# A one-hot embedding lookup on TensorE taken 512 samples at a time from the third pair on, in a DLRM top tower

## The edit

From pair 2 on, most lookups handle the samples of two pairs at once: five tables (4 to 8) take an even pair with the odd pair behind it, four tables (0 to 3) take an even pair with the odd pair ahead of it, so a part of each is looked up a pair early. The sums for the later pair go into slots of `features` that were padding; odd pairs use slots 5 to 31 and even pairs 0 to 26. A matmul of such a lookup has 512 columns, and one block of its one-hot matrix takes twice the room, so that the three buffers hold 5, 4 and 4 blocks: lookups are cut into chunks of 3 to 5 blocks, and the ring goes by chunks. The tenth field is looked up for pairs 2, 3 and 4 (before: 1 and 2), so its table is split into the two parts one pair later. Samples come in the order of `features`, and ids are loaded by lookup into five places. The loop over pairs is unrolled. The third lookup of pair 1 goes to a bank of its own.

In units of one block of 256 samples (two matmuls of 256 columns, or half of two of 512), the lookups made ahead of pairs 0 to 7 are 78, 88, 88, 78, 78, 78, 78, 78 before, and 78, 78, 130, 92, 84, 72, 84, 36 after.

```diff
@@ -35,7 +35,7 @@
 SLOT_PITCH = 32
 TILE, PAIR = 128, 256
 PAIRS = BATCH // PAIR
-EXTRA_PAIRS = (1, 2)
+EXTRA_PAIRS = (2, 3, 4)
 J = 4
 GROUPS = TILE // J
 
@@ -50,7 +50,20 @@
 KT_MAX = max(KTS)
 ONEHOT_SLOTS = 3
 
-ID_PARTS = ((0, 1), (1, 3), (3, 6), (6, 10))
+SLOT_BLOCKS = KTS[0:ONEHOT_SLOTS]
+
+
+
+EVEN_FIRST, ODD_FIRST = (4, 5, 6, 7, 8), (0, 1, 2, 3)
+SHIFT = 5
+
+
+EXTRA_AT = len(ODD_FIRST)
+DENSE_AT = EXTRA_AT + 1
+GATHERED_AT = DENSE_AT + 1
+EVEN_FIRST_AT = GATHERED_AT + NGATHER - 1
+TABLE_AT = {k: n for n, k in enumerate(ODD_FIRST)} | {k: EVEN_FIRST_AT + n for n, k in enumerate(EVEN_FIRST)} | {
+    K1H: EXTRA_AT}
 
...
+
+
+
+LOOKUPS = (
+    [(k, (0,)) for k in range(K1H)],
+    [(k, (1,)) for k in range(K1H)],
+    [(k, (2, 3)) for k in EVEN_FIRST] + [(k, (2,)) for k in ODD_FIRST] + [(K1H, (2,))],
+    [(k, (4, 3)) for k in ODD_FIRST] + [(K1H, (4, 3))],
+    [(k, (4, 5)) for k in EVEN_FIRST],
+    [(k, (6, 5)) for k in ODD_FIRST],
+    [(k, (6, 7)) for k in EVEN_FIRST],
+    [(k, (7,)) for k in ODD_FIRST],
+)
...
 def lookups(s):
-    return K1H + is_extra(s)
+    return len(LOOKUPS[s])
 
 
 def lookups_before(s):
-    return K1H * s + extras_before(s)
+    return sum(lookups(p) for p in range(s))
+
+
+def plan_chunks():
+
+    chunks = []
+    for s, made in enumerate(LOOKUPS):
+        for i, (k, pairs) in enumerate(made):
+            begin = 0
+            while begin < KTS[k]:
+                room = [SLOT_BLOCKS[(len(chunks) + n) % ONEHOT_SLOTS] // len(pairs) for n in range(ONEHOT_SLOTS)]
+                left = KTS[k] - begin
+                count = next(n for n in range(1, 2 * ONEHOT_SLOTS) if sum((room * 2)[:n]) >= left)
+                size = min(room[0], -(-left // count))
+                chunks.append((s, i, begin, begin + size))
+                begin += size
+    return chunks
+
+
+CHUNKS = plan_chunks()
+
+
+def chunks_of(s, i):
+    return [c for c, chunk in enumerate(CHUNKS) if chunk[0:2] == (s, i)]
+
+
+def chunks_of_pair(s):
+    return [c for c, chunk in enumerate(CHUNKS) if chunk[0] == s]
+
...
+def groups_after(s, i):
+
+    late = groups(s) - lookups(s)
+    return range(max(i + late, 0) if i else 0, max(i + late + 1, 0))
+
+
+def first_slot(s):
+    return SHIFT * (s % 2)
 
 
 def groups(s):
@@ -131,8 +222,8 @@
                          for k in range(NTABLES)]
         table_lo = [sbuf(f"table_lo{k}", [128, KTS[k], D], f32r) for k in range(NTABLES)]
         table_hi = [sbuf(f"table_hi{k}", [128, KTS[k], D], f32r) for k in range(NTABLES)]
-        onehot = [sbuf(f"onehot{i}", [128, KTS[i], PAIR], f32r) for i in range(ONEHOT_SLOTS)]
-        ids = sbuf("ids", [128, NTABLES * PAIR], i16)
+        onehot = [sbuf(f"onehot{i}", [128, SLOT_BLOCKS[i] * PAIR], f32r) for i in range(ONEHOT_SLOTS)]
+        ids = sbuf("ids", [128, ID_PLACES * ID_COLS], i16)
         row_idx = sbuf("row_idx", [128, sum(KT_OF)], i32)
         ident = sbuf("ident", [128, 128], f32)
...
-        def lookup_bank(k):
-            return x_bank[k % 2] if k < K1H else g_bank[0]
+        def lookup_sums(s, i):
+
+
+            if (s, i) == (1, EARLY):
+                return t_bank[TBANKS - 1][:, 0:PAIR // TILE, :].rearrange("d f p -> d (f p)")
+            bank = g_bank[0] if in_gram_bank(s, i) else x_bank[i % 2]
+            return bank[:, 0:PAIR * len(LOOKUPS[s][i][1])]
+
+        def in_gram_bank(s, i):
+            return i == lookups(s) - 1 and lookups(s) % 2 == 0
+
+        def onehot_block(c, kt):
+            s, i, begin, end = CHUNKS[c]
+            width = PAIR * len(LOOKUPS[s][i][1])
+            return onehot[c % ONEHOT_SLOTS][0:KROWS, width * (kt - begin):width * (kt - begin + 1)]
...
+            def load_ids(n):
+                if n >= ID_PLACES:
+                    s, _, end = ID_LOADS[n - ID_PLACES]
+                    sp.wait_ge(onehot_made, chunks_of(s, end - 1)[-1] + 1)
+                begin = sum(load_width(m) for m in range(n))
+                place, width = ID_COLS * (n % ID_PLACES), load_width(n)
+                sp.dma_start(ids[:, place:place + width], ids_onehot[0:1, begin:begin + width].broadcast_to([128, width])
+                             ).then_inc(ids_loaded[n % ID_PLACES], 16)
...
+            def step(s):
+                if s > 0:
...
-                if load_more:
-
-                    sp.wait_ge(dense_placed, next_pair)
-                    load_dense_feature(next_pair)
-                    sp.wait_ge(onehot_made, onehots)
-                    load_all_ids(next_pair)
-
-            for pair in range(EXTRA_PAIRS[-1] + 1):
-                step(pair, pair == 0, True)
-            with sp.Fori(EXTRA_PAIRS[-1] + 1, PAIRS - 2) as s:
-                step(s, False, True)
-            step(PAIRS - 2, False, False)
+                if s > 0:
+                    sp.wait_ge(h1_summed, M1 * s)
+                load_dense(s)
+                if s + 2 < PAIRS:
+                    sp.wait_ge(dense_placed, s + 2)
+                    load_dense_feature(s + 2)
+                    load_ids_of(s + 2)
...
+            def make_onehot(c):
+                s, i, begin, end = CHUNKS[c]
+                k, pairs = LOOKUPS[s][i]
+                width, blocks_made = PAIR * len(pairs), end - begin
+                load, col, end_col = ids_at(s, i)
+                dve.wait_ge(ids_loaded[load % ID_PLACES], 16 * (load // ID_PLACES + 1))
+                if c >= ONEHOT_SLOTS:
+                    dve.wait_ge(chunk_multiplied, c - ONEHOT_SLOTS + 1)
                 dve.tensor_tensor(
-                    onehot[k % ONEHOT_SLOTS][0:KROWS, :, :],
-                    ids[0:KROWS, PAIR * k:PAIR * (k + 1)].unsqueeze(1).broadcast_to([KROWS, KTS[k], PAIR]),
-                    numbers(KTS[k]).unsqueeze(2).broadcast_to([KROWS, KTS[k], PAIR]),
+                    onehot[c % ONEHOT_SLOTS][0:KROWS, 0:blocks_made * width].rearrange("p (t c) -> p t c", c=width),
+                    ids[0:KROWS, col:end_col].unsqueeze(1).broadcast_to([KROWS, blocks_made, width]),
+                    numbers(KTS[k])[:, begin:end].unsqueeze(2).broadcast_to([KROWS, blocks_made, width]),
                     ALU.is_equal).then_inc(onehot_made, 1)
 
...
+            def step(s):
+                first, last = s == 0, s == PAIRS - 1
+                coming = [] if last else chunks_of_pair(s + 1)
+                begin, end = (EARLY, 2 * EARLY) if first else (0, ONEHOT_SLOTS)
                 copy_blocks(s, 0, first)
-                if not last:
-                    begin, end = (EARLY, 2 * EARLY) if first else (0, ONEHOT_SLOTS)
-                    for k in range(begin, end):
-                        make_onehot(s + 1, k, False)
+                for c in coming[begin:end]:
+                    make_onehot(c)
                 if not first:
                     multiply_outputs(s - 1)
                 copy_blocks(s, 1, first)
...
-                        if first and k == 5:
-                            split_table(K1H)
+                for n, c in enumerate(coming[end:]):
+                    make_onehot(c)
+                    if s + 1 == EXTRA_PAIRS[0] and n == 3:
+                        split_table(K1H)
                 if first:
...
-            def copy_lookup(s, k):
-                act.wait_ge(lookup_done, lookups_before(s) + k + 1)
-                act.activation(slot(1 + NGATHER + k if k < K1H else NGATHER), in_order(lookup_bank(k)[:, 0:PAIR]),
+            def copy_lookup(s, i):
+                k, pairs = LOOKUPS[s][i]
+                slots = features[:, :, :, :].rearrange("d u p f -> d f (u p)")
+                at = TABLE_AT[k] + first_slot(pairs[0])
+                act.wait_ge(chunk_multiplied, chunks_of(s, i)[-1] + 1)
+                act.activation(slots[:, at:at + SHIFT * len(pairs) - SHIFT + 1:SHIFT, :],
+                               lookup_sums(s, i).rearrange("d (h c) -> d h c", c=PAIR),
                                ACT.Copy).then_inc(lookup_copied, 1)
...
-            def look_up(s, k, first):
-                pe.wait_ge(onehot_made, lookups_before(s) + k + 1)
-                if first:
+            def look_up(s, i):
+                k, pairs = LOOKUPS[s][i]
+                sums = lookup_sums(s, i)
+                if s == 0 or (k == K1H and s == EXTRA_PAIRS[0]):
                     pe.wait_ge(table_split, parts_split(k))
-                if k == K1H:
-                    if s == EXTRA_PAIRS[0]:
-                        pe.wait_ge(table_split, parts_split(K1H))
+                if in_gram_bank(s, i):
                     pe.wait_ge(gram_copied[0], 2 * GBANKS * s)
                     pe.wait_ge(gram_copied[1], 2 * GBANKS * s)
-                elif k >= 2:
-                    pe.wait_ge(lookup_copied, lookups_before(s) + k - 1)
-                for kt in range(KTS[k]):
-                    for part, table in enumerate((table_hi[k], table_lo[k])):
-                        last_mm = pe.matmul(lookup_bank(k)[:, 0:PAIR], table[0:KROWS, kt, :],
```

(174 more changed lines are left out.)

27 lines of the change are left out of this document (6 added, 21 removed).

## The computation

```python
# 2048 samples, 26 fields, 128 values per embedding row
e = jnp.stack([tbl_f[ids[:, f]] for f in range(26)], axis=1)       # [2048, 26, 128]
combined = jnp.concatenate([dense_output[:, None, :], e], axis=1)  # [2048, 27, 128]
interactions = jnp.einsum('bfd,bgd->bfg', combined, combined)
z = jnp.concatenate([dense_output, interactions[:, iu, ju]], axis=1)  # pairs above the diagonal
h = jnp.concatenate([z, dense_output], axis=1)
h = jnp.maximum(h @ W_top1 + b_top1, 0.0)    # 607 -> 512
h = jnp.maximum(h @ W_top2 + b_top2, 0.0)    # 512 -> 256
y = h @ W_top3                               # 256 -> 1
```

## Where the time went without the edit

| what | value |
|---|---|
| time, median of 3 | 366.8 us (366.75 to 367.41) |
| the profiled execution's own time | 366.85 us |
| its span | 365.0 us |
| PE (matmul) busy | 348.2 us, 95% |
| DVE busy | 247.4 us, 68% |
| ACT busy | 185.5 us, 51% |
| POOL busy | 255.9 us, 70% |
| PE in the chain that ended last | 84% of the span |
| DVE in that chain | 11% of the span |
| largest part of the chain | PE x_bank L637, 35% |
| granted TensorE clock, mean | 1.0 |

### Its profile

The page is one execution under the profiler, slowest core; times in us unless marked ns, Lnnn a source line. Parts: engine busy times, 40 slices in busy tenths (PEclk is TensorE's granted clock), DMA queues, the critical chain, the costliest instruction groups (busy, mean ns, idle before and its releaser), DMA issues.

```text
span 365.0 us, 9932 instructions
## 1 busy us (share of the span) xinstructions
PE 348.2 (95%) x4090; PEld 323.9 (89%) x4090; DVE 247.4 (68%) x245; ACT 185.5 (51%) x383; POOL 255.9 (70%) x276
## 2 busy tenths in 40 slices
PE   6886798999999999999999999999999999999997
PEld 5776688998899988998899988998899988998886
DVE  6999978939589294956669294956669294963130
ACT  1898547355534545444644545444643545444553
POOL 5777777777777777777777777777777777777020
DMA  5992743342242422442233411532233421422110
GB/s 182 371 343 79 230 125 89 89 124 59 53 121 60 124 52 61 123 111 66 57 92 85 129 51 51 129 86 87 55 91 84 124 55 50 108 58 54 41 25 2
DMA packets 21366, 36.29 MB, mean 99 GB/s; under 512 B 6856, under 2 KB 13466, under 8 KB 21338
## 3 DMA queue, kind: packets, MB, share of 16 engines
q0 software_dynamic: 8704, 17.62, 18.5%
q1 hardware_dynamic: 12634, 18.27, 16.1%
HBM read 32.72 MB, written 0.01 MB: 90 GB/s over the span
## 4 chain that ended last, share of the span: by engine, by line
PE 84%; DVE 11%; issue 2%; DMA 1%; ACT 1%; SPq 0%; DVEq 0%
PE x_bank L637 35%; PE g_bank L679 15%; PE x_bank L710 11%; DVE onehot L430 8%; PE t_bank L653 8%; PE x_bank L725 7%; PE x_bank L698 4%; DVE table_lo L418 3%; PE g_bank L637 1%; PE t_bank L725 1%; DMA row_idx<-row_index 1%; PE x_bank L731 1%; DVE blocks L444 1%; PE g_bank L710 1%; ACT blocks L526 0%
## 5 line engine op out<-in xcount | busy, mean ns | idle before, releaser
L390 POOL DMA_INDIRECT rows<-tbl,index x268 | 253.3, 945 | 83.6 <-issue 79.5
L430 DVE TENSOR_TENSOR onehot<-ids,row_number 128x2048 fp32r<-128x2048 int16 (+1 forms) x74 | 178.6, 2468 | 17.2 <-PE x_bank L637 16.9
L637 PE MATMUL x_bank<-onehot,table_hi 128*128 128x256 f32 x624 | 154.8, 289 | 8.2 <-issue 4.4
L637 PE MATMUL x_bank<-onehot,table_lo 128*128 128x256 f32 x624 | 151.3, 283 | 0.0
L637 PEld LDWEIGHTS x_bank<-onehot,table_hi 128*128 128x128 f32 x624 | 119.3, 191 | 12.9 <-issue 12.0
L637 PEld LDWEIGHTS x_bank<-onehot,table_lo 128*128 128x128 f32 x624 | 119.6, 192 | 0.0
L562 ACT ACTIVATE features<-x_bank 128x256 f32<-128x256 f32 x72 | 45.7, 635 | 85.7 <-PE x_bank L637 79.5
L444 DVE COPY blocks<-g_bank 26x208 f32<-26x208 f32 x128 | 46.6, 364 | 56.3 <-PE g_bank L679 51.7
L679 PEld LDWEIGHTS g_bank<-features 128*58 128x58 f32 x2048 | 57.6, 133 | 9.3 <-issue 4.3
L679 PE MATMUL g_bank<-features 128*58 128x52 f32 x2048 | 61.3, 217 | 2.6 <-ACT features L514 1.5
L526 ACT ACTIVATE blocks<-g_bank 26x208 f32<-26x208 f32 x128 | 43.2, 337 | 24.2 <-PE g_bank L679 21.3
(11 more groups left out here) (44 smaller groups left out, 125.9 us busy)
## 6 DMA issues: line engine op xcount, KB each, us to landing
rows<-tbl,index POOLq DMA_INDIRECT x268
table_raw<-tbl SPq DMA_DIRECT2D x6, 512.0 KB, 11.5
table_raw<-tbl SPq DMA_DIRECT2D x4, 640.0 KB, 12.4
ids<-ids_onehot SPq DMA_DIRECT2D x8, 256.0 KB, 3.9
ids<-ids_onehot SPq DMA_DIRECT2D x8, 192.0 KB, 3.6
ids<-ids_onehot SPq DMA_DIRECT2D x8, 128.0 KB, 3.2
dense_feature<-dense_t SPq DMA_DIRECT2D x8, 128.0 KB, 2.6
dense<-dense_t SPq DMA_DIRECT2D x8, 128.0 KB, 2.4
```

What stands on the lines that cost most here:

```text
L390: pool.indirect_dma_start(out=rows[u][:, n, :], out_offset=None, in_=tables[GATHER_FIELDS[n]], in_offset=bass.IndirectOffsetOnAxis(ap=inde ...
L430: dve.tensor_tensor(onehot[k % ONEHOT_SLOTS][0:KROWS, :, :], ids[0:KROWS, PAIR * k:PAIR * (k + 1)].unsqueeze(1).broadcast_to([KROWS, KTS[k ...
L637: last_mm = pe.matmul(lookup_bank(k)[:, 0:PAIR], table[0:KROWS, kt, :], onehot[k % ONEHOT_SLOTS][0:KROWS, kt, :], start=kt + part == 0, st ...
```

## Expected

The prediction took TensorE to bound the lookup phases before, with DVE becoming the slower engine ahead of pairs 2 and 3. Its differences by phase were summed to about -3.5, so 363.3 us, 8 in 10 between 359.0 and 367.0.

## On the chip

Slower: a run takes 0.71% more time than it did.

| | before | after |
|---|---|---|
| time, median | 366.8 us | 369.75 us (369.58 to 369.81) |
| ratio, 95% interval | | 1.0071 [1.0058, 1.0083] |
| span of the profiled execution | 365.0 us | 367.9 us |
| PE busy | 348.2 us | 349.4 us |
| DVE busy | 247.4 us | 250.9 us |

A forecast was written before the change was run, and what follows sets the result against it.

The forecast's parts named there:

- the phases of pairs 4 and 6: Lookup phases ahead of pairs 4 and 6: forecast to shorten by 0.6 us each.
- gathered rows in step 1: Gathers: forecast only to fit into the short last step, POOL being busy 16.12 of 21.30 us a phase; no step 1 term.
- at the start: Ahead of pair 1: 10 units, the table split and one wait fewer, forecast at -4 us.
- +11 us for pair 2: Phase ahead of pair 2: 106 units of DVE after the first chunk, split, chunk starts and tail, about 35 against 23.9 us.
- +3 for pair 3: Phase ahead of pair 3: DVE again sets the length, 24.5 us against 21.3.
- -2 for pair 5: Phase ahead of pair 5: forecast to shorten by 2 us, without working.
- -10 for pair 7: Phase ahead of pair 7: 42 units fewer at 0.240 us each, forecast at -10 us.
- VectorE at 0.275 us a unit: One-hot work in the lookup phases: DVE makes a unit in 0.275 us, slower than TensorE now uses one up.
- the length of a wide matmul: Lookup matmuls on TensorE: 512 columns take about 0.215 us, so 416 matmuls save 10 us.
- The rival named in the prediction: 512 columns take twice 0.120 us, DVE stalls ahead of pairs 2, 3, 5 add 5 us: 368.5 us; slower given 0.13.

## Afterwards

### Why the prediction was wrong

The prediction was 363.3 us, faster by 1%; measured were 369.75 us, slower by 0.7%.

**The main cause of the slowdown is where the tenth field went.** With it back in pairs 1 and 2 and all wide lookups kept, the kernel took 364.5 us, ratio 0.9929 to the kernel before, against 1.0071 with the change whole. The change moved it from pairs 1 and 2 to pairs 2, 3 and 4, which adds one lookup in all (10 units of two 256-column matmuls). It put the split of the tenth table into the lookup phase ahead of pair 2, where VectorE is later than TensorE, and 20 units into that ahead of pair 3, where VectorE is later only because of them. (A lookup phase runs from the last feature product of a step to the first L710 instruction behind the lookups of the next pair.) With the tenth field looked up in pairs 3 and 4 alone, and so no lookup added, the kernel took 367.91 us: of the 5.2 us between 364.5 and 369.75, 3.4 go to the place and 1.8 to the additional lookup. Halving VectorE's one-hot work from pair 2 on brought the changed kernel to 365.0 us, so that VectorE's lateness cost about 4.8 us of its 369.75; 4.5 us of it show in the phases of pairs 2 and 3.

**Where the forecast missed.** The prediction summed the differences by phase. Its miss of 6.45 us is 2.6 us in the phases of pairs 4 and 6 (the wide matmul), 2.5 in that of pair 2, 0.9 for gathered rows in step 1, 0.5 for pair 3 and 0.3 for pair 7, less 0.5 at the start and 0.2 for pair 5. The last 0.3 us are its addition: the terms as they stand come to -3.2 us, not -3.5.

**Right: the work of the phases is uneven, and VectorE becomes the later engine in two of them.** The prediction gave +11 us for pair 2, +3 for pair 3, -2 for pair 5 and -10 for pair 7. The traces show +13.5, +3.5, -2.2 and -9.7. The -2 for pair 5 came near by luck: no working was given, and the forecast's own 0.216 us a unit would have made it -3.2 (72 units against 78 at 0.240). The prediction took VectorE at 0.275 us a unit, and the changed kernel's timeline shows 0.278 (21.67 us for 78 units). The Trainium skill, in "VectorE: DVE Perf Modes", section on the TRN2 errata, puts an fp32 tensor_tensor add of N elements at (N + 151) / 0.96 ns; for 2048 elements that is 2291 ns, and the trace before has 2280 ns as the median of the 74 one-hot instructions (comparisons, int16 in and fp32r out), 48 of which have 2048 elements: it agrees within 0.5%.

**Wrong: the length of a wide matmul.** The prediction estimated 0.215 us for 512 columns, on the grounds that an L710 instruction (layer 1, plain fp32, 256 columns) took 0.215 and that the change of weights would hide behind a longer stream. The wide matmuls came every 0.227 us:

```profile
240.91 0.39 PE L719 MATMUL x_bank<-onehot,table_lo 128*128 128x512 f32 x1
241.14 0.39 PE L719 MATMUL x_bank<-onehot,table_hi 128*128 128x512 f32 x1
241.37 0.39 PE L719 MATMUL x_bank<-onehot,table_lo 128*128 128x512 f32 x1
241.59 0.39 PE L719 MATMUL x_bank<-onehot,table_hi 128*128 128x512 f32 x1
```

512 columns at 2.4 GHz are 213 ns, 256 are 107; both widths carry 13 ns more (227 and 120), so nothing was hidden by the longer stream. At 0.013 us each 416 wide matmuls save 5.4 us and not 10, and only where TensorE sets the end: with every wide matmul cut in two the kernel was slower by 2.8 us, not more. The phases of pairs 4 and 6, forecast at -0.6 us each, came out at +0.6 and +0.8. In the chain of waits these are the lookups for pair 4 before the change, 78 units in 18.90 us (the transposes between them are left out here and below):

```profile
184.08 10.74 PE x_bank L637 x88
195.26 1.92 PE x_bank L637 x16
197.62 2.40 PE x_bank L637 x20
200.45 1.92 PE x_bank L637 x16
202.80 1.92 PE x_bank L637 x16
```

and with it, 84 units in 19.60 us, or 0.233 a unit:

```profile
197.44 7.49 PE x_bank L719 x32
205.37 4.54 PE x_bank L719 x20
210.35 3.70 PE x_bank L719 x16
214.49 3.87 PE x_bank L719 x16
```

The forecast's 0.216 would have made 18.1 of it. The two phases are 2.6 us of the miss. The Trainium skill, in "TensorE: Matmul & The Clock Gate", section "Back-to-back issue gap", gives N / 2.4 + 2.5 ns for the isolated gap at full clock, which would be 215.8 ns here; the trace, of a stream in which every matmul loads its weights, has 227, and the measurement decides.

**Wrong: the phase of pair 2, +11 us forecast and +13.5 measured.** The forecast added up VectorE's one-hot work (29 us), the split (1.6), the starts of its chunks (1) and a tail of TensorE behind VectorE (2), and called it 35; the terms make 33.6. In the trace the phase is 37.6 us: 2.7 before VectorE's first chunk, 29.5 of one-hot work with all starts of chunks in it, 2.0 for the split with its gap, and a tail of 3.5. So the terms that fell short are the beginning, in which VectorE waited 1.89 us for TensorE to free the first buffer of the ring, and the tail. The tail is long because the handover is not at VectorE's end. VectorE is clearly slower only in the wide part of the phase (0.278 against 0.227 us a unit). In the narrow part TensorE also has the transposes, and takes 2.35 to 2.58 us for 8 units (start of one lookup to the next, 124.03 to 126.38 and 121.45 to 124.03), where VectorE needs 2.3. So the handover is in the middle: VectorE binds until the one-hot matrix of table 1 at 121.3, and behind it TensorE works alone for 11.2 us. VectorE's later work is nearly free, its earlier work isn't: moving only the table split from the wide part behind the one-hot matrix of table 3 took the phase from 37.6 to 35.8 us, with VectorE just as busy, and the kernel from 1.0071 to 1.0024 of the time before.

**Missed: the gathers in step 1.** The start gained 4.5 us by the removed work (4 were forecast), but pair 1 now gathers its 17th field, and GpSimd starts a gather every 1.25 us from the start on, 68 for pairs 0 and 1 in place of 66. TensorE had to wait for the last rows of pair 1 until 89.0 us, and the rest of step 1 took 20.55 us in place of 19.67. With the tenth field back in pair 1 it took 19.67 again. The prediction had looked for this only in the last step, where the gathers did fit.

**The rival named in the prediction** (twice 0.120 us for 512 columns, and VectorE stalls in the phases of pairs 2, 3 and 5, at 368.5 us) came near the measured time, and by luck. Its 0.240 us for 512 columns is about as far from the measured 0.227 as the forecast's 0.215, on the other side; the kernel with every wide matmul made as two narrow ones, which is that half of the rival come true, took 372.57 us. And TensorE was busy for all of the 19.31 us of the phase of pair 5, so there was no stall.

Left open: what the low clock costs where it matters. In the phase of pair 2 TensorE ran at 1.2 GHz for 3.3 us after its idle time of 2.34 us, but VectorE, which bound the phase there, had no idle time in that stretch, so it cost the changed kernel nothing that the trace shows. No run took the low clock away alone.

### What to carry to other kernels

When two engines hand over work through a short ring, compare their rates part by part in the order of the work, not their totals: what lies ahead of the last point where the consumer waits costs nearly in full (here 1.8 of the split's 2.0 us), what lies behind it is nearly free. A change that evens out nothing but shifts work among stages has to be summed stage by stage, and an optional piece (here the tenth field, its table split and an additional lookup) belongs in a stage in which the producing engine has slack. A wider instruction saves only the fixed part of each one; read that part from two shapes of the very same instruction kind before counting on it.

### What the runs showed of the hardware that was not expected

- The time of an fp32r matmul with its weight load, beyond its columns at 2.4 GHz, was 13 ns at both 256 and 512 columns (120 and 227 ns apart), while an L710 instruction on plain fp32 with 256 columns took 215 ns.
- An idle time of TensorE of 2.34 us in the middle of dense work was followed by 3.3 us at 1.2 GHz (matmuls 0.43 us apart). With the tenth field left out of pair 2 the same was seen in the phase of pair 3: 2.04 us idle, granted clock 0.94 over the phase. With VectorE's work halved TensorE idled for 1.29 us at the same place, and the granted clock stayed at 1.00.
